# The end of a mixture-of-experts kernel: counters read in the loop, ranks loaded in pieces, rank 2 added on VectorE, two queues for the last loads and stores

**Trace summary.** One profiled execution on the slowest core, in us unless ns is written; L12 is line 12 of the kernel. 1 busy time (PEld: TensorE's weight loads), 2 busy tenths in 40 slices (PEclk: granted clock), 3 DMA queues, 4 the chain that ended last, 5 costly groups with the idle time before them and its releaser, 6 DMA issues.

```text
span 204.4 us, 4225 instructions
## 1 busy us (share of the span) xinstructions
PE 190.3 (93%) x1077; PEld 162.0 (79%) x1077; DVE 142.8 (70%) x442; ACT 84.6 (41%) x224; POOL 91.5 (45%) x103
## 2 busy tenths in 40 slices
PE   7889999999968989999999999999999999978990
PEld 5458777788946879999999999989999999956670
DVE  0699999989686598888865765785555555559165
ACT  2275665514005366666633344334334433345000
POOL 0243234000057757777667777773333344426000
PEclk9999999999999999999999999999999999999579
DMA  6990124667314899999523343443332222298264
GB/s 206 369 358 2 55 89 135 141 141 146 71 42 140 249 322 299 288 273 292 208 84 124 127 152 128 133 142 122 109 105 100 80 77 73 69 377 248 82 200 162
DMA packets 21448, 33.32 MB, mean 163 GB/s; under 512 B 3280, under 2 KB 16472, under 8 KB 21339
## 3 DMA queue, kind: packets, MB, share of 16 engines
q1 hardware_dynamic: 17347, 23.73, 37.8%
q0 software_dynamic: 3792, 8.40, 12.9%
q10 hardware_dynamic: 288, 0.93, 1.4%
HBM read 20.72 MB, written 8.26 MB: 142 GB/s over the span
## 4 chain that ended last, share of the span: by engine, by line
PE 71%; DVE 10%; DMA 8%; SPq 4%; issue 4%; ACT 1%; POOL 1%; DVEq 0%; POOLq 0%
PE bank L1189 19%; PE bank L1210 17%; PE bank L1064 7%; PE bank L1174 4%; PE bank L1199 4%; PE bank L1088 3%; PE bank L1181 3%; DMA blocks<-xr 3%; DMA spare<-results 3%; SPq L320 3%; PE bank L1309 2%; PE bank L1137 2%; PE bank L1053 2%; DVE stats L579 2%; PE bank L1028 2%
## 5 line engine op out<-in xcount | busy, mean ns | idle before, releaser
L389 POOL DMA_INDIRECT results<-spare,goal_i x47 | 48.3, 1028 | 40.2 <-DVE spare L845 34.4
L1210 PE MATMUL bank<-arena,spare 88*128 x188 | 48.3, 380 | 0.0
L382 POOL DMA_INDIRECT blocks<-rows,fetch_i x32 | 32.4, 1011 | 33.1 <-DVE fetch_i L766 23.6
L1189 PE MATMUL bank<-split,xg_hi 128*128 x188 | 45.5, 324 | 1.4 <-issue 0.7
L1189 PEld LDWEIGHTS bank<-split,xg_hi 128*128 128x128 f32 x188 | 32.8, 188 | 2.1 <-issue 2.1
L1210 PEld LDWEIGHTS bank<-arena,spare 88*128 88x128 f32 x188 | 31.9, 189 | 2.7
L533 ACT ACTIVATE spare<-bank 128x176 f32<-128x176 f32 x47 | 14.9, 317 | 37.3 <-PE bank L1189 36.6
L1189 PE MATMUL bank<-split,xg_lo 128*128 x94 | 30.3, 322 | 0.0
L836 DVE TENSOR_TENSOR spare<-bank,spare 128x176 f32<-128x176 f32 x47 | 16.0, 341 | 20.4 <-ACT spare L533 19.6
L528 ACT CAST xg_hi<-bank 128x256 fp32r<-128x256 f32 x47 | 17.5, 373 | 27.5 <-PE bank L1174 26.9
L845 DVE COPY spare<-bank 128x256 f32<-128x256 f32 x47 | 19.8, 422 | 10.4 <-PE bank L1210 10.3
(11 more groups left out here) (172 smaller groups left out, 263.6 us busy)
## 6 DMA issues: line engine op xcount, KB each, us to landing
xg<-blocks SPq DMA_DIRECT2D x46, 128.0 KB
spare<-w_in SPq DMA_DIRECT2D x16, 352.0 KB, 4.8
arena<-w_in SPq DMA_DIRECT2D x1, 2816.0 KB
split<-results SPq DMA_DIRECT2D x2, 1024.0 KB, 7.1
spare<-wpack SPq DMA_DIRECT2D x3, 385.0 KB, 7.6
blocks<-xr SPq DMA_DIRECT2D x4, 256.0 KB, 6.5
rows<-blocks SPq DMA_DIRECT2D x4, 256.0 KB, 2.3
spare<-results SPq DMA_DIRECT2D x1, 1024.0 KB, 5.9
```

The costliest lines, as they stand in the source:

```text
L382: pool.indirect_dma_start(out=blocks[:, t % BRING, :], out_offset=None, in_=rows[:, :], in_offset=bass.IndirectOffsetOnAxis(ap=fetch_i[:, ...
L389: pool.indirect_dma_start(out=results[:, :], out_offset=bass.IndirectOffsetOnAxis(ap=goal_i[:, j:j + 1], axis=0), in_=result[:, slot, :], ...
L1189: ins = pe.matmul(dst, a[:, par, half, :], split[:, bass.ds(e, 1), w, cols].rearrange("p a n -> p (a n)"), start=False, stop=half == KD - ...
L1210: ins = pe.matmul(dst, e_ht[:, par, half, :], w2[:, bass.ds(e, 1), half, :].rearrange("p a n -> p (a n)"), start=half == 0, stop=half == 1)
```

**Old kernel.**

- time, median of 3 runs: 205.53 us (205.13 to 206.87)
- time of the profiled execution: 206.64 us
- span of the profiled execution: 204.4 us
- TensorE (matmul) busy: 190.3 us, 93%
- VectorE busy: 142.8 us, 70%
- ScalarE busy: 84.6 us, 41%
- GpSimd busy: 91.5 us, 45%
- DMA, mean over the span: 163 GB/s

**Task.**

```python
# T = 1024 tokens, D = 256; 16 experts of inner size 176, top 4; 2 shared experts
x = x + cross_attention(layernorm(x), ctx)
hidden = layernorm(x)
scores = softmax(hidden @ gate_w.T)
_, indices = top_k(scores, 4)
dense_w = zeros(T, 16).at[tokens, indices].add(take(scores, indices))
for e in range(16):
    h = silu(hidden @ w1[e].T + b1[e]) * (hidden @ w3[e].T + b3[e])
    y += dense_w[:, e] * (h @ w2[e].T + b2[e])
z = silu(hidden @ sw1.T + sb1) * (hidden @ sw3.T + sb3) @ sw2.T + sb2
return x + y + z
```

**Change tried.** SyncE reads the counters in `due` in the loop, four at each of the steps 28, 31 and 34, and no longer in one go behind it. Each of the ranks 0 to 2 is loaded in eight pieces of 128 KB instead of one transfer of 1024 KB. The diagonal matrices, the ten filler products and the weighted product on TensorE are gone; VectorE adds rank 2 with eight operations of the form used for the other ranks. VectorE adds the first tile of rank 1 in the last step of the loop, and does all sums, then all of rank 2, then all finishing additions. The biases' transposed weights are signalled in two halves. The odd tiles of the last rank's loads and of the stores are issued by ScalarE, the even ones by SyncE.

```diff
-EARLY_RANKS, COUNTED, FILL = TOPK - 1, 22, 10
+EARLY_RANKS, COUNTED = TOPK - 1, 22
+READ_DUE = (28, 31, 34)
...
 @block.sync
+            counts = {}
+
+            def read_due(r):
+
+                if r == 0:
+                    sp.wait_ge(due_ready, 1)
+                counts[r] = [sp.value_load(due[0:1, n, r:r + 1], min_val=16, max_val=16 * (TILES // RING + 1))
+                             for n in range(RING)]
+
             def tile(j, slot, par):
                 if j + WRING < E:
                     load_expert(j + WRING)
                 if j + RING < TILES:
                     load_tile(j + RING, slot)
+                if j in READ_DUE:
+                    read_due(READ_DUE.index(j))
...
             sp.wait_ge(t_up, (TT + 1) * EARLY_RANKS)
-            sp.wait_ge(due_ready, 1)
-            counts = [[sp.value_load(due[0:1, n, r:r + 1], min_val=16, max_val=16 * (TILES // RING + 1)) for n in range(RING)]
-                      for r in range(EARLY_RANKS)]
             for r in range(EARLY_RANKS):
                 for n in range(RING):
                     sp.wait_ge(scattered[n], counts[r][n])
-                sp.dma_start(picked[r], by_rank[r]).then_inc(early_in[r], 16)
+                for t in range(TT):
+                    sp.dma_start(picked[r][:, t], by_rank[r][:, t]).then_inc(early_in[r], 16)
...
-            for t in range(TT):
+            for t in range(0, TT, 2):
                 sp.dma_start(picked_last[:, t], results[(t * TOPK + TOPK - 1) * P:(t + 1) * TOPK * P, :]).then_inc(picked_in[t], 16)
-            for t in range(TT):
+            for t in range(0, TT, 2):
                 sp.wait_ge(y_done, t + 1)
                 sp.dma_start(out[t * P:(t + 1) * P, :], x1[:, t, :]).then_inc(stored, 16)
...
 @block.scalar
-            def diagonals(first):
-                act.wait_ge(t_xt, TILES)
-                act.wait_ge(weight_ready, 1)
-                for t in range(first, first + TT // 2):
-                    act.activation(diag[:, t, :], cb[:, IDENT:IDENT + P], ACT.Copy, scale=weight[:, t, 2:3]).then_inc(diag_ready, 1)
...
-                if j >= TILES - 2:
-                    diagonals((j - TILES + 2) * TT // 2)
...
-            act.wait_ge(dense_done, 1)
             for n in range(2):
+                act.wait_ge(dense_done, n + 1)
                 act.copy(dense_t[:, n * HALF:(n + 1) * HALF], bank[0:E, n, :]).then_inc(dense_copied, 1)
+            for n in range(RING):
+                act.wait_ge(scattered[n], turn_of(TILES - 1 - (TILES - 1 - n) % RING))
+            act.wait_ge(t_down, TILES)
+            for t in range(1, TT, 2):
+                act.dma_start(picked_last[:, t], results[(t * TOPK + TOPK - 1) * P:(t + 1) * TOPK * P, :]).then_inc(picked_in[t], 16)
+            for t in range(1, TT, 2):
+                act.wait_ge(y_done, t + 1)
+                act.dma_start(out[t * P:(t + 1) * P, :], x1[:, t, :]).then_inc(stored, 16)
...
 @block.vector
                 if j >= TILES - 3:
                     add_rank(0, range(TT)[3 * (j - TILES + 3):3 * (j - TILES + 4)])
+                if j == TILES - 1:
+                    add_rank(1, range(1))
...
-                dve.wait_ge(early_in[r], 16)
+                dve.wait_ge(early_in[r], 16 * TT)
...
-            add_rank(1, range(TT))
+            add_rank(1, range(1, TT))
...
             def finish(t):
                 dve.wait_ge(picked_in[t], 16)
-                dve.wait_ge(sums_ready, t + 1)
+                dve.wait_ge(third_added, t + 1)
...
             for t in range(TT):
                 add_sums(t)
-                if t > 0:
-                    finish(t - 1)
-            finish(TT - 1)
+            dve.wait_ge(early_in[2], 16 * TT)
+            dve.wait_ge(sums_ready, TT)
+            for t in range(TT):
+                dve.scalar_tensor_tensor(x1[:, t, :], picked[2][:, t, :], weight[:, t, 2:3], x1[:, t, :],
+                                         ALU.mult, ALU.add).then_inc(third_added, 1)
+            for t in range(TT):
+                finish(t)
...
 @block.tensor
             for t in range(TT):
                 ins = pe.transpose(bank[0:E, t // 4, t % 4 * P:(t % 4 + 1) * P], lg_exp[:, t, :], ident)
-            ins.then_inc(dense_done, 1)
+                if t % 4 == 3:
+                    ins.then_inc(dense_done, 1)
...
-            def weigh(t):
-
-                pe.wait_ge(diag_ready, t + 1)
-                ins = pe.matmul(bank[:, 2 + t // 2, t % 2 * D:(t % 2 + 1) * D], diag[:, t, :], picked[2][:, t, :], start=False,
-                                stop=t % 2 == 1, skip_group_check=True)
-                if t % 2 == 1:
-                    ins.then_inc(weighted, 2)
...
-            for n in range(FILL):
-                pe.matmul(bank[:, 6, 0:2 * P], sums[:, 1, :], cb[:, BEFORE:GRID].bitcast(BF16), start=True, stop=True)
-            pe.wait_ge(early_in[2], 16)
-            for t in range(TT):
-                weigh(t)
```

More of the change, by code:

```diff
@@ L206, in build @@
         before = flat_xg[:, E * E:2 * E * E].rearrange("p (e f) -> p e f", e=E)
-        diag = x.rearrange("p t d -> p (t d)")[:, 0:TT * P].rearrange("p (t q) -> p t q", t=TT)
         dense_t = spare[0:E, 0:T]
@@ L253, in build @@
             sem("ranks_ready"), sem("due_ready"), sem("sums_ready"))
-        dense_done, dense_copied, diag_ready, weighted = (
-            sem("dense_done"), sem("dense_copied"), sem("diag_ready"), sem("weighted"))
-        first_added, second_added, y_done, stored = sem("first_added"), sem("second_added"), sem("y_done"), sem("stored")
+        dense_done, dense_copied, weighted = (
+            sem("dense_done"), sem("dense_copied"), sem("weighted"))
+        first_added, second_added, third_added, y_done, stored = (
+            sem("first_added"), sem("second_added"), sem("third_added"), sem("y_done"), sem("stored"))
         block = ctx.enter_context(nc.Block())
@@ L1308, in second_bias @@
                 pe.wait_ge(dense_copied, t // 4 + 1)
-                pe.matmul(bank[:, 2 + t // 2, t % 2 * D:(t % 2 + 1) * D], weigh_t[:, t * P:(t + 1) * P],
-                          cb[0:LO, TAB + 2 * INTER:COUNT], start=t % 2 == 0, stop=False, skip_group_check=True)
-            def weigh(t):
-                pe.wait_ge(diag_ready, t + 1)
-                ins = pe.matmul(bank[:, 2 + t // 2, t % 2 * D:(t % 2 + 1) * D], diag[:, t, :], picked[2][:, t, :], start=False,
-                                stop=t % 2 == 1, skip_group_check=True)
+                ins = pe.matmul(bank[:, 2 + t // 2, t % 2 * D:(t % 2 + 1) * D], weigh_t[:, t * P:(t + 1) * P],
+                                cb[0:LO, TAB + 2 * INTER:COUNT], start=t % 2 == 0, stop=t % 2 == 1,
+                                skip_group_check=True)
                 if t % 2 == 1:
```

**Effect.** Run time went down by 1.4%.

The kernel after takes 203.33 us (median of 17 runs, 202.61 to 205.07), the kernel before 206.87 us beside it (median of 17 runs, 205.13 to 209.38). The ratio is 0.9857, with a 95% interval of 0.9823 to 0.9890: faster by 1.4%, where 2.7% was forecast. That is about 3.0 us; the medians are 3.5 us apart, and so are the spans of the two profiled executions, 200.9 and 204.4 us. Single executions of one kernel differ by 2 to 4 us; those more than 1.5% above the fastest of the same kernel are left out of every ratio and of the medians and counts of runs in the experiments.

What follows compares the result with a forecast made beforehand. The end was taken as set by a chain from the last tiles through the last scatter and a VectorE tail. VectorE ending 5.5 us earlier, last store unchanged, gave 205.53 - 5.5 = 200.0 us, between 198.2 and 202.6.

Steps and rivals of the forecast that it cites:

- The wait of 1.60 us for rank 0 goes, worth 1.5 us: VectorE in the loop: with counters read earlier, ranks 0 and 1 land before they are wanted, minus 1.5 us.
- The last scatter lands 1.1 us earlier because the loop ends earlier: End of the loop: minus 1.5 us for the wait, plus 0.4 for one rank 1 addition, so scatter 1.1 us earlier.
- the 0.41 counted: VectorE before the last result copy: one addition of rank 1 placed there, 3.25 / 8 = 0.41 us.
- the way to the other side: SyncE's issues and counter reads delay tile loads, rank 2 lands late: 207.5 us; slower by over 1%: 0.03.
- The last loads go out near 191.0: After the last scatter: last loads issued near 191.0 instead of 192.14, the first there 2.3 us later, at 193.3.
- Rank 1 ends at 187.8, the sums at 189.8: VectorE after the loop: rank 1's additions end about 187.8, sums follow TensorE's bias products to about 189.8.
- Rank 2 costs 3.25 us and the finishes 3.3: VectorE's tail: rank 2's additions take 3.25 us, to 193.1; eight finishing additions take 3.3 us.
- VectorE ends at 196.7: End of VectorE's work: near 196.7 instead of 202.19, 5.5 us earlier.
- 0.3 allowed ahead of the finishes: VectorE between rank 2's end at 193.1 and the finishing additions' start near 193.4.
- The last store takes 2.2 us: Very end: the last store takes 2.2 us to the span's end, as before.

**Why the gain came, and why it was half of what was forecast.**

The forecast was 200.0 us, 5.5 us less than 205.53, within 198.2 to 202.6. Measured were 203.33 us, outside that range. The kernel before, run beside it, took 206.87 us: 1.3 of the 3.3 us by which the time was missed lie in the start, which was the median of three runs. The gain was 3.5 us by the medians and 3.0 us by the ratio of 0.9857, so it was forecast 2.0 to 2.5 us too large.

**The main cause of the measured gain** is that rank 2 no longer goes through TensorE at the very end. Before, VectorE had added rank 1 by 189.6 and then stood idle 6.27 us, because the last of the biases, ten filler products (2.31 us) and the weighted product (5.08 us) came before the sums, from 190 to 196 us at a granted clock of 0.5, which is 1.2 GHz. After, it adds rank 2 itself in that time, in 3.25 us. Two runs bear on it:

- The move alone, on the kernel before, shortened VectorE's way from the last result copy to its end from 16.13 to 12.76 us, 3.4 of the 3.8 us that the whole change won there. The time showed less, 204.89 against 205.71 us (ratio 0.9964, 0.9915 to 1.0012), for one queue issued the stores and the span ended 3.6 us behind VectorE.
- With rank 2 put back on TensorE and all else as after, the kernel took 205.70 us, against 203.50 for the kernel after on the same chip, and VectorE waited 4.74 us again. That is 2.2 of the 3.4 us between the kernels before and after on that chip.

The second is shown for that chip alone. On the chip of the first, four runs with rank 2 put back had 202.08 to 204.72 us, median 202.99, against 205.71 for the kernel before: nearly the whole gain without the move. The kernel after didn't run beside them. Two of the four had a mean granted clock of 0.994 and 0.993, so it may be that the move pays only where the clock has fallen ahead of the weighted product; no profile shows these two runs. And the parts of the change don't add up one by one: with rank 2 on TensorE the rest of the change still shortened VectorE's way by 2.3 us, to 13.83 us, with biases that began 0.86 us earlier behind the last copy. That earlier start wasn't tried alone.

VectorE's account from the last result copy to its end closes: 16.13 us before, 12.36 after. The idle time takes 6.27 away, rank 2 adds 3.25, one addition of rank 1 that now stands earlier takes 0.40, and sums and finishes in two rows instead of in turn take 5.98 instead of 6.29: together 3.7 less.

Point by point:

- *The wait of 1.60 us for rank 0 goes, worth 1.5 us.* The wait went: with the counter reads moved alone, the way from the copy ahead of rank 0 to the last copy took 4.85 instead of 6.14 us, 1.3 less. But it did not reach the end of the loop in the kernel after.
- *The last scatter lands 1.1 us earlier because the loop ends earlier.* This step failed. The last result copy began at 186.22, against 186.06, and the last scatter was issued when it was before. Two things took the 1.3 us back. The piece of rank 1 ahead of that copy costs 0.6 us, not the 0.41 counted: the last two copies are 1.74 us apart, 1.13 before. And the loop came to its last tiles 0.83 us later. In this profile that was after a gather of token rows, for which SyncE waited 3.8 us; in four of the seven profiles with reads in the loop (a second one of the kernel after among them) TensorE waited between 138 and 152 us for a tile whose load stood behind the first reads, at a cost of 0.7 to 1.2 us, and in none of the three without them. The prediction had named that delay only as the way to the other side and put it at nothing in its sum.
- *The last loads go out near 191.0.* They went out at 189.78, with the scatter issued at the same time as before: it took 2.9 us from the scatter's issue to the loads and not 5.2, while the DMA engines moved 127 GB/s between 188 and 190 and not 306. With whole ranks it was 3.9 us (187.46 to 191.37), but with rank 2 on TensorE 4.0 at 58 GB/s, so the traffic isn't shown to be the reason. This gain lay off the path: VectorE began to finish at 195.33.
- *Rank 1 ends at 187.8, the sums at 189.8.* The first is 0.3 us too early by the prediction's own terms: 189.64 before, less 1.1 and 0.41, is 188.1. The second is a term mis-sized: eight sums behind rank 1 take 2.73 us on VectorE, and 2.0 were allowed, because they were set by TensorE's biases. VectorE was the limit: rank 1 ended at 189.40, the sums at 192.05.
- *Rank 2 costs 3.25 us and the finishes 3.3.* Right: 3.25 and 3.25. Without the sums' waits between them they go at 0.41 us a tile.
- *VectorE ends at 196.7.* It ended at 198.58, 1.9 us later: rank 1 ended 1.6 us late, the sums took 0.7 more, and 0.3 allowed ahead of the finishes was not needed.
- *The last store takes 2.2 us.* Right, 2.3. The second queue was credited with the loads; it matters at the stores, where the span ended 0.6 us later behind VectorE with one queue, and 1.3 us later when the early reads and pieces were missing as well. The times of the kernel with one queue, 203.74 against 203.50 us, don't show it.

The clock's fall is seen in every profile: after the loop TensorE's busy time sinks (1.24 of 2 us between 186 and 188 before), and between 184 and 192 us, at 190 in the kernels before and after, the granted clock falls to 0.5. With rank 2 put back, TensorE was busy throughout from 190 to 194 at 0.54 and 0.61, and the clock was at 1.00 again from 194 to 196. The Trainium skill, "TensorE: Matmul & The Clock Gate", section "What's actually happening", says that the throttled 1.2 GHz is the default state and that activity releases it; the traces agree. What the clock costs here is read from the biases: 3.72 us with the clock at 1.0, 7.19 us where it had fallen before they began.

**What to carry to other kernels.**

At the end of this kernel a small product on TensorE was not cheap: it ran on a clock that had fallen, and everything after it waited. An engine that is idle there can do the same work sooner, as here in 3.25 us in place of an idle 6.27. When such a wait is filled, the next limit is the serial sum of the engine that fills it, so add up all its operations once more, in order, before the gain is written down. Register reads that are moved off the end sit in a queue that other engines depend on. And take the time before and the time after from the same set of runs: here the start alone moved by 1.3 us.

**What the hardware showed that was not expected.**

- A counter read costs SyncE 0.6 us: the records of twelve of them start between 168.7 and 175.3 in the kernel before, though each load itself is recorded with 0.27 us. The Trainium skill, "DMA: Bandwidth & Descriptors", section "Latency and other measured facts", gives a floor of about 600 ns for such a load. The spacing agrees with it, though it also holds a register operation of 0.15 us.
- In two profiles in which TensorE waited 0.3 or 0.4 us for a late tile, the loop lost 0.7 and 0.8 us: idle time of 0.27 and 0.28 us followed in TensorE at the next product, behind the register read of the expert's number, and its first two products took 0.58 instead of 0.48 us. That the register read is the reason was not tried.
- The scatter of one tile took anything from 2.3 to 5.2 us, with the same 128 rows, from its issue to the loads that wait for it (2.3 in the kernel after with the reads moved out of the loop, 2.9 in the kernel after, 5.2 in the kernel before). What decides it stayed open.
